# Zero products at the start, a second bank pair for edge sums, and tap sums copied by two engines in turn

## The edit

PE multiplies zeros (a part of `kf` that POOL clears first) 20 times before the first transpose and 4 times after it. The inner edge products of tile 1 now go to the banks `YB` and stand ahead of the tap sums; they stood behind them. ACT's powers and gray parts and DVE's gray parts are in another order; DVE makes the seam weights and the last low parts before `c_decay`, not after it. ACT copies the chunks 0, 2, 4, 6 of the tap sums, DVE 1, 3, 5, 7.

```diff
+        EB = [EDGE, YB] + (TILES // 2 - 2) * [EDGE]
+        C_IN = bank[7][:, 0:P]
+        IDLE = bank[6]
+        still = kf[:, 0, 0, :].bitcast(BF16)
...
-            sp.wait_ge(s_kq, MP // KCH)
+            sp.wait_ge(s_kq, MP // KCH // 2)
+            sp.wait_ge(s_kq_dve, MP // KCH // 2)
...
+            pool.memset(kf[:, 0, 0, :], 0.0).then_inc(s_still, 1)
...
             gray_first(0, 0)
+            powers(far_at, range(3), Q)
             act.wait_ge(s_stencil_in, 16)
             act.activation(stencil[:, 0].rearrange("p f x l -> p (f x l)"), stencil_in, ACT.Copy).then_inc(s_sth, 1)
+            gray_hi(0, 0)
+            powers(far_at, range(3, 5), Q)
             gray_first(1, 0)
-            powers(far_at, range(4), Q)
-            gray_hi(0, 0)
+            powers(far_at, range(5, 9), Q)
             gray_hi(1, 0)
             gray_first(0, 1)
             gray_first(1, 1)
-            powers(far_at, range(4, NB), Q).then_inc(s_far, 1)
+            powers(far_at, range(9, NB), Q).then_inc(s_far, 1)
...
-            for i in range(MP // KCH):
+            for i in range(0, MP // KCH, 2):
                 act.wait_ge(s_ksum, i + 1)
...
+            def keep_busy(n):
+
+                for _ in range(n):
+                    pe.matmul(IDLE, still[:, 0:P], still, start=True, stop=True)
+
+            pe.wait_ge(s_still, 1)
+            keep_busy(20)
             pe.wait_ge(s_const, 16)
             pe.wait_ge(s_param, 16)
-            pe.transpose(bank[2][:, 0:P], c_in, IDENT).then_inc(s_ct, 1)
+            pe.transpose(C_IN, c_in, IDENT).then_inc(s_ct, 1)
+            keep_busy(4)
             pe.wait_ge(s_pad, 2)
             first_edges()
+            edges_inside(1)
...
                 if n == 0 and i >= 4:
-                    pe.wait_ge(s_kq, i - 3)
+                    pe.wait_ge(s_kq_dve if i % 2 else s_kq, (i - 4) // 2 + 1)
...
             edges_seam(0)
-            edges(1)
+            edges_seam(1)
             edges(2)
+            pe.wait_ge(s_abs, 4)
...
             gray_rest(0, 0)
-            gray_rest(1, 0)
             dve.wait_ge(s_sth, 1)
...
             gray_lo(0, 0)
+            gray_rest(1, 0)
+            gray_rest(0, 1)
             gray_lo(1, 0)
-            gray_rest(0, 1)
             gray_rest(1, 1)
-
-            dve.wait_ge(s_ct, 1)
-            dve.wait_ge(s_cz, 1)
-            dve.wait_ge(s_far, 1)
-            for mh in range(2):
-                r = slice(64 * mh, 64 * mh + 64)
-                dve.tensor_tensor(c_decay[r, :, mh, :], bank[2][r, 0:P].unsqueeze(2).broadcast_to([64, MP, NB]),
-                                  far[r], ALU.mult).then_inc(s_cd, 1)
-            gray_lo(0, 1)
-            gray_lo(1, 1)
...
+            gray_lo(0, 1)
+            gray_lo(1, 1)
+
+            dve.wait_ge(s_ct, 1)
+            dve.wait_ge(s_cz, 1)
+            dve.wait_ge(s_far, 1)
+            for mh in range(2):
+                r = slice(64 * mh, 64 * mh + 64)
+                dve.tensor_tensor(c_decay[r, :, mh, :], C_IN[r].unsqueeze(2).broadcast_to([64, MP, NB]),
+                                  far[r], ALU.mult).then_inc(s_cd, 1)
+
+            def copy_taps(i):
+                dve.wait_ge(s_ksum, i + 1)
+                dve.tensor_copy(kq_at(i), KSUM[i % 4][0:Q, :].rearrange("q (m h b) -> q m h b", h=2, b=NB)
+                                ).then_inc(s_kq_dve, 1)
 
             gray_rest(2)
+            copy_taps(1)
+            copy_taps(3)
+            copy_taps(5)
+            copy_taps(7)
             gray_rest(3)
```

More of the change, by code:

```diff
@@ L161, in front, with kq_at @@
         kq = xT[0:Q].rearrange("q a (b m) -> q (a b) m", m=M)
+        def kq_at(i):
+            return kq.rearrange("q b (h m) -> q m h b", h=2)[:, i * KCH:(i + 1) * KCH]
         r1T = image[:].rearrange("p n c q m -> p (n c q m)")[0:R1, 6 * W2:6 * W2 + TOKENS]
@@ L183, in front @@
         s_decay, s_ksum = sem("s_decay"), sem("s_ksum")
+        s_still, s_kq_dve = sem("s_still"), sem("s_kq_dve")
         s_kq, s_relay, s_kd, s_kf, s_kfc = sem("s_kq"), sem("s_relay"), sem("s_kd"), sem("s_kf"), sem("s_kfc")
@@ L352, in abs_edges @@
                         act.wait_ge(s_h, n - 1)
-                    act.activation(half_abs[:, n % 2, f, :], EDGE[f], ACT.Abs, scale=0.5).then_inc(s_abs, 1)
+                    act.activation(half_abs[:, n % 2, f, :], EB[n][f], ACT.Abs, scale=0.5).then_inc(s_abs, 1)
             def deviation(g):
@@ L433, in _ @@
             gray_first(3)
-            for i in range(MP // KCH):
+            for i in range(0, MP // KCH, 2):
                 act.wait_ge(s_ksum, i + 1)
-                act.activation(kq.rearrange("q b (h m) -> q m h b", h=2)[:, i * KCH:(i + 1) * KCH],
-                               KSUM[i % 4][0:Q, :].rearrange("q (m h b) -> q m h b", h=2, b=NB), ACT.Copy).then_inc(s_kq, 1)
+                act.activation(kq_at(i), KSUM[i % 4][0:Q, :].rearrange("q (m h b) -> q m h b", h=2, b=NB), ACT.Copy
+                               ).then_inc(s_kq, 1)
             abs_edges(0)
@@ L504, in edges_inside @@
                 for f in range(2):
-                    pe.wait_ge(s_abs, 2 * n - 1 + f)
+                    if n >= 2:
+                        pe.wait_ge(s_abs, 1 + f if n == 2 else 2 * n - 1 + f)
                     for st, x in ((0, 0), (0, 1), (1, 0)):
                         for dx in range(3):
-                            pe.matmul(EDGE[f], stencil[:, st, f, dx, :], gray[:, x, lh, b:b + 2, dx:dx + M],
+                            pe.matmul(EB[n][f], stencil[:, st, f, dx, :], gray[:, x, lh, b:b + 2, dx:dx + M],
                                       start=(st + x + dx == 0), stop=False)
@@ L531, in edges_seam @@
                 for f in range(2):
-                    pe.matmul(EDGE[f], seam[:, f, lh, :], edge_rows[:, g % 2, :, 0:M],
+                    pe.matmul(EB[n][f], seam[:, f, lh, :], edge_rows[:, g % 2, :, 0:M],
                               start=False, stop=True).then_inc(s_edge, 1)
```

## The program it belongs to

```python
gray = einsum('bchw,c->bhw', x, (0.2989, 0.587, 0.114))          # 8 images, 256 x 256
edges = conv(gray, scharr, padding='SAME')                         # 2 filters, 3 x 3
h = abs(edges).sum(axis=filters) / 2
at = exp(log_dt)[:, None, None] * -exp(A_log)[None, None, :] * t[None, :, None]
K = einsum('mn,mln->ml', C_re, exp(at))                            # the taps: 64 states summed
y = irfft(rfft(h, 2 L) * rfft(K, 2 L))[..., :L] + h * D            # causal convolution over rows
h = layernorm(h + y)
out = layernorm(h + moe(h))    # shared expert plus the best 2 of 8 experts, 256 -> 1024 -> 256
```

## The kernel as it stood

| what | value |
|---|---|
| median time (3 runs) | 463.43 us (462.75 to 464.83) |
| time of the profiled execution | 465.02 us |
| its span | 463.2 us |
| PE busy | 432.9 us (93%) |
| DVE, ACT busy | 355.0 us (77%), 314.0 us (68%) |
| PE busy from 0 to 7.5 us | 0.00 us |
| first edge sums on PE, 18 products | start at 9.51 us, take 6.16 us |
| PE from 9.5 to 12.0 us | 6 of these products, 2.49 us |
| edges of tile 1 inside its rows, 18 products | start at 27.39 us, take 4.46 us |
| seam weights on DVE | 18.47 to 20.00 us |
| PE busy from 18.0 to 20.0 us | 2.00 us, 72 tap sum records |
| PE busy from 41 to 90 us | 47.60 of 49 us |

### One profiled run, no edit

The page is one execution under the profiler, slowest core; times in us unless marked ns, Lnnn a source line. Parts: engine busy times, 40 slices in busy tenths (PEclk is TensorE's granted clock), DMA queues, the critical chain, the costliest instruction groups (busy, mean ns, idle before and its releaser), DMA issues.

```text
span 463.2 us, 9043 instructions
## 1 busy us (share of the span) xinstructions
PE 432.9 (93%) x3414; PEld 392.3 (85%) x3414; DVE 355.0 (77%) x485; ACT 314.0 (68%) x577; POOL 236.3 (51%) x162
## 2 busy tenths in 40 slices
PE   2889999989999799999999999999999999999995
PEld 1766656446889699999999999999999999999995
DVE  4853976593489788789868788887888898785997
ACT  6862414473954569678868967787886778787465
POOL 3020699780000327486858948686784866261000
PEclk9999999999999899999999999999999999999998
DMA  8354341111000687478766847876684877213805
GB/s 287 107 162 149 103 187 47 39 51 47 0 1 3 239 289 275 154 279 282 264 233 226 290 176 283 278 258 241 226 296 169 289 272 262 104 46 101 276 2 181
DMA packets 28225, 83.08 MB, mean 179 GB/s; under 512 B 3525, under 2 KB 18446, under 8 KB 21398
## 3 DMA queue, kind: packets, MB, share of 16 engines
q1 hardware_dynamic: 24006, 71.49, 44.3%
q0 software_dynamic: 3744, 10.23, 5.8%
q10 hardware_dynamic: 432, 0.79, 0.5%
HBM read 72.78 MB, written 9.31 MB: 177 GB/s over the span
## 4 chain that ended last, share of the span: by engine, by line
PE 49%; DVE 14%; issue 5%; DMA 3%; POOL 1%; ACT 1%; SPq 0%; DVEq 0%; POOLq 0%; ACTq 0%
PE psum L1182 22%; PE psum L1167 18%; PE psum L1160 4%; PE psum L1162 2%; DVE hrow L1470 2%; DVE h_lo L1283 2%; PE psum L1196 2%; DMA xs<-rows_d,sources 2%; DVE stats L1454 1%; DMA raw<-ys_d 1%; DVE odd L1402 1%; DMA ys_d<-y,places 1%; POOL h_hi L999 1%; DVE w L1254 0%; ACT h_hi L1070 0%
## 5 line engine op out<-in xcount | busy, mean ns | idle before, releaser
L1283 DVE TENSOR_TENSOR h_lo<-scratch,h_hi 128x1024 fp32r<-128x1024 f32 (+1 forms) x64 | 68.1, 1069 | 26.0 <-POOL h_hi L999 19.9
L1005 POOL DMA_INDIRECT xs<-rows_d,sources x39 | 61.1, 1566 | 51.6 <-DVE sources L1434 33.5
L1182 PE MATMUL psum<-w,h_hi 128*128 128x256 f32 x464 | 83.4, 283 | 3.3 <-DVE h_lo L1283 3.3
L1012 POOL DMA_INDIRECT ys_d<-y,places x39 | 71.0, 1821 | 15.5 <-issue 8.2
L1182 PEld LDWEIGHTS psum<-w,h_hi 128*128 128x128 f32 x464 | 71.4, 191 | 3.7 <-issue 3.7
L1167 PE MATMUL psum<-x_split,w 128*128 128x256 f32 x576 | 71.4, 283 | 2.9 <-issue 1.6
L1167 PEld LDWEIGHTS psum<-x_split,w 128*128 128x128 f32 x576 | 69.2, 188 | 4.2 <-issue 2.4
L1182 PE MATMUL psum<-w,h_lo 128*128 128x256 f32 x232 | 64.9, 280 | 0.0
L1182 PE MATMUL psum<-w_hi,h_hi 128*128 128x256 f32 x208 | 59.7, 287 | 0.0
L1182 PE MATMUL psum<-w_hi,h_lo 128*128 128x256 f32 x208 | 58.8, 283 | 0.0
L1182 PE MATMUL psum<-w_lo,h_hi 128*128 128x256 f32 x208 | 58.8, 283 | 0.0
(11 more groups left out here) (216 smaller groups left out, 938.0 us busy)
## 6 DMA issues: line engine op xcount, KB each, us to landing
raw<-in_W_dram SPq DMA_DIRECT2D x28, 1024.0 KB, 5.2
odd<-in_W_dram SPq DMA_DIRECT2D x24, 1024.0 KB, 5.3
image<-in_x_dram SPq DMA_DIRECT2D x6, 768.0 KB, 7.3
rows_d<-hrow SPq DMA_DIRECT2D x4, 512.0 KB, 2.9
raw<-ys_d SPq DMA_DIRECT2D x8, 256.0 KB, 5.0
odd<-ys_d SPq DMA_DIRECT2D x8, 256.0 KB, 6.6
image<-in_x_dram SPq DMA_DIRECT2D x4, 384.0 KB, 6.5
b_rows<-in_b_dram SPq DMA_DIRECT2D x1, 1152.0 KB
```

The lines of the kernel that those rows point to most:

```text
L1005: pool.indirect_dma_start(xs[:, u % 2, j, :], None, rows_d, bass.IndirectOffsetOnAxis(ap=sources[:, tile:tile + 1].bitcast(U32), axis=0)). ...
L1012: pool.indirect_dma_start(ys_d, bass.IndirectOffsetOnAxis(ap=places[:, tile:tile + 1].bitcast(U32), axis=0), y[:, u % 2, j, :], None).then ...
L1182: mm = pe.matmul(RB[:, 0:M] if last and j else G2[par][:, j * M:(j + 1) * M], h[:, par, ic, j * P:(j + 1) * P], w[wpar][:, ic, :], start=( ...
L1283: dve.tensor_tensor(h1_lo[:, at[0], at[1], at[2]], h1[:, at[1], at[2]], h1_hi[:, at[0], at[1], at[2]].bitcast(F32), ALU.subtract).then_inc ...
```

## Forecast, written ahead of the run

Tap-sum production until about 27 us, then SP's queue, bound the kernel; a start 1.2 us later and 0.8 us saved on copies put the last copy at 26.9 us against 26.82, so 463.4 us, range 461.7 to 465.0.

## Measured

The edit cost 0.87% of the run time.

The changed kernel took 467.84 us (median of 4 executions, 467.22 to 468.20) against 463.37 us (4 executions, 462.75 to 464.83) before: ratio 1.0087, 95% interval 1.0064 to 1.0109. It is slower by about 4.5 us. A second set of the same kernel gave 467.99 us, ratio 1.0089 (1.0063 to 1.0115).

The account below looks back on a forecast made before the run.

Parts of the forecast that it names:

- Its frame: Production of the tap sums bounds until about 27 us, then SP's queue; the end moves as the last tap copy moves.
- the sum that stood on this frame: End of the last tap copy: 19.0 + 7.1 + about 0.8 = 26.9 us, against 26.82; net about 0.1 us later.
- The tap sums start 1.2 us later, near 19.0 us.: Ahead of the tap sums: c_decay, behind last low parts and seam weights, starts near 14.3 us, not 13.15; plus 1.2 us.
- The copies pace PE; freed of them, all chunks take 7.1 us.: Tap sums: copies on ACT take 0.98 us each, PE alone 0.89 us a chunk; 7.1 instead of 7.94, gain 0.8 us.
- The 0.8 us counted as a gain: Tap sums: the gain expected when tap copies no longer pace PE, eight chunks taking 7.1 us instead of 7.94.
- A copy takes 0.8 us.: End of the tap sums: one last copy of about 0.8 us follows PE's chunks.
- The zeros only fill idle time, at no cost.: PE ahead of 9.5 us: zeros fill idle time and bring first edge products from 0.42 us each to 0.25.
- The 4.46 us taken from PE turn into waiting for seam rows.: PE behind the taps: the 4.46 us of tile 1's inner edges, moved ahead, become waiting for seam rows.
- The rival that I named, zeros at the low clock level pushing everything back to 467 us,: Zeros take 10 us, first edges pass 11 us, tap sums start 8 us late: 467 us; slower had chance 0.13.

## Afterwards

### Why the prediction was wrong

The prediction said no change: 463.4 us, at most 465.0. The kernel took 467.84 us against 463.37, 4.5 us more. Its frame held as far as image 6: that stretch moves with the last copy of the tap sums, because SP's queue (relay of the taps, seam rows, images 6 and 7) hangs on it. With all copies on one engine or on two, with the zeros or without, the seam product of pair 1 followed the last copy at 10.8 to 11.6 us.

The step that failed is the sum that stood on this frame. It put the last copy at 26.9 us and added nothing behind it, and it took the added instructions and the earlier transfers for free. The last copy ended at 28.36 us, 1.8 us later than in the second and more typical trace of the kernel before (26.53), and image 7 came another 1.1 us late behind it.

**The main cause is when PE's own program is fetched: 1.9 us of the 2.8 us that the front part loses.** PE's instructions come in packets of 0.02 MB through the same DMA engines as the images, and the change moved both. The seam rows of pair 0 left at 13.84 in place of 18.64 us, as DVE now makes the low parts sooner, and the loads of images 4 and 5 behind them at 18.1 in place of 22.9 us. A packet for the tap sums then came late: PE stopped for 0.80 us in one trace and 1.47 us in another. In all four traces with such a stop it stands behind the same 222 products of PE, and PE went on 1.3 to 1.5 us after the packet had ended. Holding these two loads until the sixth chunk of the tap sums removed the stop and let the front part end 0.7 us sooner.

The change also put 24 products of zeros ahead in PE's program, so that a later packet comes in the midst of image 7's transfer (at 43.8 us; before, at 45.9 us, behind it). Image 7 came 3.6 us after image 6 in place of 2.5, and the edges of tile 3 wait for ACT, whose program takes image 7 first. The kernel before with 24 narrow products of zeros, as many instructions but hardly any work, shows this alone: the same tap sums, image 7 3.33 us after image 6, and 465.32 us against 464.09, 1.2 us more. In eleven traces image 7 follows after 2.4 to 2.5 us in the four whose packet lies elsewhere, and after 3.3 to 3.7 us in the seven whose packet lies inside.

With both undone (the two loads held, and so many narrow zeros added that the later packet comes ahead of image 7) the kernel took 465.53 us, 2.3 us less than the change as it was; its front part shows only 0.9 us of that (last logits at 121.36 against 122.29 us). The later packet now lay among the relay of the taps, whose issues took 5.92 us in place of 5.24. That the packets are PE's is inferred from these places and times; the rows name no engine.

Of the typical distance, then, by the traces of 462.2 us (before) and 465.8 us (changed): 0.8 us from the start of the tap sums (17.52 to 18.33 us), 0.8 us from the hole, 0.2 us from a slower last copy and small rest, 1.1 us from image 7; in all 2.9 us at tile 3 and 2.8 us at the end of the last logits, of 3.6 us at the end of the span. The prediction's steps, one by one:

- *The tap sums start 1.2 us later, near 19.0 us.* They started at 18.33 us, 0.5 us later than in the first trace of the kernel before and 0.8 us later than in the second. The term was sized too high: DVE began c_decay at 13.68 us, not 14.3: in the new order its gray sums of images 0 and 1 ended at 11.62 us, 0.3 us sooner than before, and c_decay had no more idle time ahead of it.
- *The copies pace PE; freed of them, all chunks take 7.1 us.* This is the step that failed first. With the copies split they still started 0.97 us apart: PE's own pace. A count of 72 records in a 2 us slice takes in records cut by its edges; 7.94 us by 8 chunks, 0.99 us, was the number to trust. With all eight copies back on ACT, the last one ended at 28.26 us against 28.36. The 0.8 us counted as a gain never was there. That the tap sums started 0.7 us sooner than forecast nearly made up for it; that is luck.
- *A copy takes 0.8 us.* It took 1.02 to 1.07 us on DVE and 1.03 on ACT; the last one before took 1.04, and 0.98 us is the distance between two copies.
- *The zeros only fill idle time, at no cost.* They do bring the first edges from 6.16 to 4.47 us. But they are instructions, which moved the fetch (1.1 us at image 7), and where nothing else is moved they are harmful twice: the kernel before with the full zeros alone took 466.65 us against 463.69. PE finished its edges early, idled 3.62 us for c_decay, and the tap sums began at a granted clock of 0.50 and took 9.16 us in place of 7.94. The combined change escapes that, because the inner edges of tile 1 fill the gap. Without the zeros it starts its tap sums 2.4 us later, and took 467.77 us, the same time.
- *The 4.46 us taken from PE turn into waiting for seam rows.* Right. PE idled 3.76 us and ran pair 1's first edges for 6.72 us, at half the clock up to 37.1 us, and the seam rows still came 0.39 us after them.
- *The rival that I named, zeros at the low clock level pushing everything back to 467 us,* gave a time near the measured one and was not what happened: the 20 zeros ended at 8.2 us, and the first edges could start at 9.41 us, 0.1 us sooner than before.

What the front part leaves, about 0.8 us between these two traces and 1.7 us by the medians (4.5 less 2.8), arises later. There the granted clock falls to 0.50 near the first gathered rows, in every trace. In the changed kernel's first trace, alone of the eleven, it fell behind them, and the distance to before grew by 1.1 us; in its second it fell ahead and the distance stayed. So the change doesn't fix the place. Whether the change makes the costly place more frequent is open: holding images 4 and 5 back brought the front part 0.7 us and the median only 0.25, while with these two loads held and the narrow zeros added the front part was the same within 0.2 us and the median 2.1 us lower.

### What to carry to other kernels

Before transfers are moved ahead, or instructions are added to an engine, look where the packets of the instruction queue lie: here one that came late behind large transfers stopped the engine for up to 1.5 us, and a transfer that was waited for ended 1.1 us late with one inside it. Work that only keeps PE busy has to reach up to the next real work; here it made PE finish early and idle 3.6 us, and the stage behind it started at half the clock. And before a helper is split over two engines, divide the producer's whole length by its chunks: if that is the copy's own pace, nothing will come of it.

### What was not expected of the hardware

- One packet of the instruction queue, 0.02 MB, took 1.09 us of one DMA engine among image transfers (3.4% of 16 engines in 2 us) and went with a delay of a 768 KB image by 0.8 to 1.2 us. The inferred reason is that the image is complete only with its last share.
- PE stopped for 0.42, 0.80 and 1.47 us behind the same 222 products where the packet came 2.9, 3.5 and 3.9 us after the first tap sum, and not at all where it came after 1.9 us.
- PE stood idle 1.44 to 2.15 us ahead of the tap sums in the kernel before and kept its full clock; after 3.62 us idle it was granted 0.50.
